# Part of a running sum in a feed-forward product goes from VectorE to ScalarE and GpSimd

## The diff under test

In the blocks 1, 3, ..., 13 of every batch element, `z_bank[0]` is no longer scaled and added by VectorE. ScalarE copies it with its scale into a new buffer `z_part` (two slots), and GpSimd adds that to `z_sum[:, 0, :]`. VectorE keeps c = 1 in all blocks, and c = 0 in the even blocks and block 15. ScalarE's step of block f stands in its list in block f + 2, behind the activation and ahead of the steps for the next element's `h`; GpSimd's stands behind its `a` step. The semaphore counts are adapted.

```diff
+        z_part = sb("z_part", [P, 2, SEQ])
...
+        def by_gpsimd(f, c):
+            return c == 0 and f % 2 == 1 and f < NF - 1
+        def vector_sums(b, f, c):
+            order = [(n, m) for n in range(NF) for m in range(NS) if not by_gpsimd(n, m)]
+            return b * len(order) + (order.index((f, c)) + 1)
+        SIDE_SUMS = NF // 2 - 1
...
+            def add_z(b, f):
+                if exists(b) and by_gpsimd(f, 0):
+                    pool.wait_ge(z_scaled, b * SIDE_SUMS + (f // 2 + 1))
+                    pool.wait_ge(z_summed, vector_sums(b, f - 1, 0))
+                    nc.gpsimd.tensor_tensor(z_sum[:, 0, :], z_sum[:, 0, :], z_part[:, f // 2 % 2, :],
+                                            ALU.add).then_inc(z_added, 1)
...
                     a_los(*back(b, f, 1))
+                    add_z(*back(b, f, 2))
...
+            def scale_z(b, f):
+                if exists(b) and by_gpsimd(f, 0):
+                    act.wait_ge(z_full, (b * NF + f) * NS + 1)
+                    wait(act, z_added, b * SIDE_SUMS + (f // 2 - 1))
+                    nc.scalar.activation(z_part[:, f // 2 % 2, :], z_bank[0][:, :], ACT.Copy,
+                                         scale=s2_col[:, 0, f:f + 1]).then_inc(z_scaled, 1)
...
                     activate(*back(b, f, 1))
+                    scale_z(*back(b, f, 2))
                     if f in NEXT_H and NEXT_H[f] in H_EARLY:
                         scale_h(b + 1, NEXT_H[f])
                         h_his(b + 1, 1 - par, NEXT_H[f])
...
                     for c in range(NS):
+                        if by_gpsimd(f, c):
+                            continue
                         dve.wait_ge(z_full, n * NS + (c + 1))
                         if f:
-                            dve.wait_ge(z_summed, (n - 1) * NS + (c + 1))
+                            if by_gpsimd(f - 1, c):
+                                dve.wait_ge(z_added, b * SIDE_SUMS + f // 2)
+                            else:
+                                dve.wait_ge(z_summed, vector_sums(b, f - 1, c))
...
                     if n_is_later(b, f):
-                        pe.wait_ge(z_summed, (n - 1) * NS + (c + 1))
+                        before = back(b, f, 1)
+                        if by_gpsimd(before[1], c):
+                            pe.wait_ge(z_scaled, before[0] * SIDE_SUMS + (before[1] // 2 + 1))
+                        else:
+                            pe.wait_ge(z_summed, vector_sums(*before, c))
```

More of the change, by code:

```diff
@@ L1232, in feed_forward @@
         acc_full, z_full, out_ready = sem("acc_full"), sem("z_full"), sem("out_ready")
-        z_summed, z_turned = sem("z_summed"), sem("z_turned")
+        z_scaled, z_added, z_summed, z_turned = (sem(n) for n in ("z_scaled", "z_added", "z_summed", "z_turned"))
         block = ctx.enter_context(nc.Block())
@@ L1592, in turn_z @@
                     group_used(*used, c)
-                    pe.wait_ge(z_summed, (b * NF + NF - 1) * NS + (c + 1))
+                    pe.wait_ge(z_summed, vector_sums(b, NF - 1, c))
                     for t in range(TT):
```

## The program it belongs to

```python
residual = x
h = (x - mu) * rsqrt(var + EPS) * ln_gamma + ln_beta
w1 = (fc1_q - 128).reshape(4, 128, 2048) * fc1_scales[:, None, :]     # 512 x 2048
y = silu(h @ w1 + fc1_bias)
w2 = (fc2_q - 128).reshape(16, 128, 512) * fc2_scales[:, None, :]     # 2048 x 512
z = y @ w2 + fc2_bias
out = residual + 0.5 * z
```

## The kernel as it stood

| what | value |
| --- | --- |
| median of three runs | 2116.9 us |
| the profiled execution | 2111.01 us, span 2109.1 us |
| TensorE matmuls busy, whole span | 1981.1 us (94%) |
| VectorE busy | 1767.9 us (84%) |
| ScalarE busy | 1155.3 us (55%) |
| GpSimd busy | 787.1 us (37%) |
| 1300 to 1500 us: TensorE, VectorE, ScalarE, GpSimd | 197.34, 179.11, 102.95, 84.70 us of 200 |
| 900 to 950 us (first batch element): VectorE | 49.93 us of 50 |

### One profiled run, no edit

How to read it: one execution, slowest core, us unless ns; L and a number is a source line. 1 busy time by engine, 2 the same in 40 slices (tenths; PEclk the granted TensorE clock), 3 DMA queues, 4 the chain that set the end, 5 groups by cost and what they waited for, 6 DMA issues and landing times.

```text
span 2109.1 us, 35893 instructions
## 1 busy us (share of the span) xinstructions
PE 1981.1 (94%) x10836; PEld 1668.6 (79%) x10836; DVE 1767.9 (84%) x2616; ACT 1155.3 (55%) x2504; POOL 787.1 (37%) x633
## 2 busy tenths in 40 slices
PE   7779999999999999787999999999999999999998
PEld 6567888888888888576788888888888888888887
DVE  3488888888888887597889888889889898898887
ACT  3377666666766666354445544544554455455443
POOL 1023333233323333364344434434443443344342
PEclk9889999999999999899999999999999999999999
DMA  9712332322222313430110111011001101100100
GB/s 220 175 40 60 98 100 82 87 80 75 80 75 87 108 56 109 132 101 14 41 41 3 39 42 41 2 41 41 13 29 41 42 1 41 42 11 31 41 21 21
DMA packets 150677, 126.57 MB, mean 60 GB/s; under 512 B 89264, under 2 KB 106032, under 8 KB 150528
## 3 DMA queue, kind: packets, MB, share of 16 engines
q1 hardware_dynamic: 150528, 124.68, 20.1%
HBM read 81.00 MB, written 43.65 MB: 59 GB/s over the span
## 4 chain that ended last, share of the span: by engine, by line
PE 37%; DVE 11%; issue 4%; DMA 3%; ACT 1%; SPq 1%; DVEq 0%; POOL 0%; POOLq 0%; ACTq 0%
PE acc L1563 12%; PE g_bank L1546 8%; PE g_bank L1549 7%; DVE y L1436 7%; PE z_bank L1580 4%; PE z_bank L1583 4%; DVE z_sum L1447 3%; DMA x<-x_kept_dram 2%; PE g_bank L1522 1%; DMA out_x<-x 1%; ACT y L1371 1%; SPq L1274 1%; DVE stats L1076 1%; DVE x L1468 0%; DVE mv L1085 0%
## 5 line engine op out<-in xcount | busy, mean ns | idle before, releaser
L1436 DVE SCALAR_TENSOR_TENSOR y<-g_bank,s_col,y 128x512 f32<-128x512 f32 x768 | 575.0, 749 | 79.8 <-ACT y L1371 39.2
L1317 POOL TENSOR_TENSOR a<-y,a 128x512 fp32r<-128x512 f32 x256 | 331.4, 1295 | 562.1 <-ACT y L1380 562.1
L1371 ACT ACTIVATE y<-g_bank,b_col,s_col 128x512 f32<-128x512 f32 x256 | 198.9, 777 | 479.2 <-PE g_bank L1549 477.5
L1546 PE MATMUL g_bank<-hT,w 128*128 128x512 f32 x1024 | 419.1, 409 | 31.7 <-issue 17.9
L1563 PEld LDWEIGHTS acc<-w,a 128*128 128x128 f32 x3072 | 400.4, 189 | 20.9 <-POOL a L1317 0.8
L1563 PE MATMUL acc<-w,a 128*128 128x256 f32 x3072 | 412.1, 284 | 0.4 <-POOL a L1317 0.4
L1549 PE MATMUL g_bank<-hT,w 128*128 128x512 f32 x1024 | 406.7, 397 | 0.0
L1447 DVE SCALAR_TENSOR_TENSOR z_sum<-z_bank,s_col,z_sum 128x512 f32<-128x512 f32 x480 | 336.4, 742 | 21.2 <-PE z_bank L1583 19.1
L589 POOL TENSOR_TENSOR prob<-prob,inv 128x1232 f32<-128x1232 f32 x64 | 144.1, 2252 | 433.1 <-DVE inv L771 433.1
L1546 PEld LDWEIGHTS g_bank<-hT,w 128*128 128x128 f32 x1024 | 193.9, 189 | 111.4 <-DVE y L1436 30.9
L651 ACT ACTIVATE prob<-prob,neg_peak 128x77 f32<-128x77 f32 x1024 | 274.8, 355 | 2.2 <-DVE neg_peak L763 2.2
(11 more groups left out here) (103 smaller groups left out, 2693.8 us busy)
## 6 DMA issues: line engine op xcount, KB each, us to landing
x_sb<-in_x SPq DMA_DIRECT2D x16, 1024.0 KB, 5.6
res<-in_x SPq DMA_DIRECT2D x64, 256.0 KB, 3.1
x_kept_dram<-res SPq DMA_DIRECT2D x64, 256.0 KB, 2.0
x<-x_kept_dram SPq DMA_DIRECT2D x16, 1024.0 KB, 5.2
out_x<-x SPq DMA_DIRECT2D x64, 256.0 KB, 2.4
k_kept_dram<-k_out SPq DMA_DIRECT2D x32, 154.0 KB, 5.9
k_diag<-k_kept_dram SPq DMA_DIRECT2D x64, 77.0 KB, 3.2
v_kept_dram<-v_out SPq DMA_DIRECT2D x9, 512.0 KB, 2.7
```

Of the source, the lines that this page charges most:

```text
L1317: nc.gpsimd.tensor_tensor(a[:, f % 2, LO, :], y[:, f % 2, :], a[:, f % 2, HI, :].bitcast(F32), ALU.subtract).then_inc(a_lo, 1)
L1371: nc.scalar.activation(y[:, f % 2, :], g_bank[0][:, :], ACT.Identity, scale=s1_col[:, 0, f:f + 1], bias=b1_col[:, f:f + 1]).then_inc(y_beg ...
L1436: nc.vector.scalar_tensor_tensor(out=y[:, f % 2, :], in0=g_bank[k][:, :], scalar=s1_col[:, k, f:f + 1], in1=y[:, f % 2, :], op0=ALU.mult, ...
L1546: nc.tensor.matmul(g_bank[k][:, :], w[f][:, hi], hT[par][:, HI, k, :], start=True, stop=False)
```

## On the chip

Change in run time: +0.98%.

The kernel with the change takes 2136.98 us (median of 5 runs, 2129.84 to 2141.27) against 2116.14 us before on the same chip: ratio 1.0098, 95% interval 1.0075 to 1.0121. It is slower by about 1%, 21 us. In a second comparison, on another chip, the ratio was 1.0115 (1.0097 to 1.0134).

A forecast was written before the change was run, and what follows sets the result against it. TensorE was taken as the feed-forward limit, VectorE close behind. Per element 1.6 us lost against 1.1 won, 0.5 x 15 = 8 us slower, less 4 in the first element: 2121 us, between 2106 and 2135.

The forecast's parts named there:

- Element 0: First batch element, VectorE busy 49.93 of 50 us: moving sums off VectorE was to give back some 4 us more.
- ScalarE pays by its order: Scalings ahead of the next h rows (block 9) and h column (block 11): TensorE stalls 1.0 and 0.6 us, 1.6 per element.
- The relief: TensorE's waits for VectorE's y and z sums, 2.5 us per element: half reaches the matmuls, about 1.1 us comes back.
- The later elements together: The 15 elements after the first: 1.6 us lost against 1.1 won in each, 0.5 x 15 = 8 us slower.
- The sum: Whole kernel: 8 us slower, less 4 in the first element, giving 2121 us; slower had chance 0.46.

## Afterwards

### Why the prediction was right in direction and too small

The change costs 21 us because ScalarE's scaling of two of the seven sums stands ahead of steps that TensorE waits for, in each element that prepares a next one, and because in element 0 (the first batch element, where the weights are still being converted) GpSimd's added work holds up VectorE. Moving the sums of these two blocks alone (7 and 9, not in element 0) made the kernel slower by 1.17%, 24 us; moving the other five alone made it 0.21%, 5 us, faster.

- **Element 0: the step that failed.** The prediction took 4 us off for element 0, since VectorE's 49.93 busy us of 50 there were taken as work that a moved sum shortens. Element 0 lost 13.5 us instead (124.1 to 137.6; 136.4 in a trace from a second chip). By the times it lost 6 to 10 us: the whole change has the ratios 1.0098 and 1.0115 on two chips, the change without element 0 has 1.0069 on a third. The busy time was in part waiting: a conversion step of the weights that needs 0.41 us took up to 2.03 us already before the change, while a GpSimd instruction ran beside it. With the added work the three kinds of conversion steps took 10.4 us more, against 4.6 us given back by the moved sums; VectorE waited 4.6 us more for ScalarE's part of the weights, held behind the scaling; and GpSimd's last add stood ahead of the maximum whose result TensorE waits for behind element 0, so that this gap grew by 3.1 us. These parts overlap and are no split of the 13.5 us. In TensorE's own time it is 8.7 us more idle and 4.8 us more for the same matmuls, at a mean granted clock of 0.89 instead of 0.93. With the change kept out of element 0 that element took 125.9 us, so the loss is the change's. With the new steps put late in the lists it took 132.3 us, and with a GpSimd add of 8 columns instead of 512 it took 135.2 us, so neither the add's length nor the order is the whole of it.
- **ScalarE pays by its order: right in mechanism, too large.** The prediction had two stalls per element, of 1.0 and 0.6 us, from ScalarE's strict order: the scaling must wait for the z bank that it copies, and the normalised rows of the next element's h, y of the next block and a transposed column of h stand behind it in ScalarE's list. Both appeared at the places named: TensorE's matmuls stood idle 0.69 us for y, ahead of the transposes of h, and 0.61 us for the h column. They come in 14 of the 15 later elements, since the last prepares no next one: 18 us in all, where the prediction had 24. The first stall was taken too large in part because the scaling took 689 ns, not 777, and the h rows started 0.1 us before its recorded end.
- **The relief: right in sign, too large.** Forecast were 1.1 us per element, 16 us in 15, from half of the 2.5 us that weight loads had waited for VectorE (half would be 1.25; the 1.1 has no working). With 18 us of stalls and 9.7 us lost in all, the traces leave about 8 us of relief for seven sums. The five sums that cause no stall brought 7.6 us by the trace and 4.8 us by the times. The prediction let all of these waits go and half of them count. With the five sums moved alone the waits for y and z sums fell from 27.3 to 15.5 us in 800 us, 1.1 us per element, and 0.3 us (by the times) to 0.5 us (by the trace) of that came back.
- **The later elements together: near, in part by luck.** Forecast was a loss of 0.5 x 15 = 8 us; the traces have 9.7 us on one chip and 8.2 us on another. The two terms were too large by some 6 and 8 us, and the errors cancelled. By the times the loss is larger: with the change kept out of element 0 the kernel took 2120.87 us against 2107.69 before on the same chip, 13 us more (10 to 19 by the interval).
- **The sum.** Forecast were +8 and -4 us, together 4; the medians have 21. Most of the error of 17 us is that of element 0, 17.5 us by the traces and 10 to 14 by the times; the rest is the later elements. The two traces stand further apart, by 27.5 us, of which 4.3 us lie ahead of the part that the change touches, where the granted clock was 0.97 against 0.98.

The Trainium skill, "Perfetto Trace Analysis", section "Optimizing Scalar/DVE Operations", warns that moving work between VectorE and GpSimd might not help, since they share an SBUF read port. In element 0 the trace agrees, with 10.4 us lost for 4.6 gained; in the later elements, where steps that read PSUM make 618 of VectorE's 710 busy us between 1200 and 2000 us before the change, five moved sums helped.

What stays open: how the loss of element 0 splits between the adds, the shifted weight steps and the lower clock, since repairing either of the first two let the other collide; and why the times give more loss than the traces: 13 us against 8 to 10 for the later elements, 24 us against 18.5 for the two sums alone. The trace of before belongs to runs of 2116 us, the 13 and 24 us to two chips where that kernel took 2108 us and of which there is no trace of it.

### What to carry to other kernels

A step moved to an engine with idle time is put at a place in that engine's list, and everything behind it inherits its wait: look at what the new engine does next and who waits for that, place by place, rather than at its busy share. Moving five of the seven sums made this kernel faster, and the other two alone, even outside the first batch element, made it as slow as all seven everywhere. Before counting on a busy engine's relief, compare the shortest and the mean time of one of its instructions: where they differ, part of its busy time may be waiting for another engine. Here a step of 0.41 us at its shortest took 0.62 us in the mean of the first batch element, and 1.15 us once GpSimd had more to do.

### What the runs showed of the hardware

A VectorE step with two SBUF inputs of 128x256 took 0.41 us at its shortest and 2.02 us beside a GpSimd instruction of 2.12 us, ending 0.28 us behind it; a conversion of 128x768 integers took 0.54 us at its shortest and 1.32 us beside GpSimd's add. VectorE's sums that read PSUM kept a mean of 740 to 741 ns in element 0 in both kernels, while GpSimd's busy time there rose from 63.4 to 74.3 us. TensorE's matmuls of 128x512 took 0.63 us behind its idle gap of 12.5 us and 0.39 us some 6 us later; over element 0 the mean granted clock was 0.93 before and 0.89 after the change. A GpSimd add of 128x8 took 0.20 us, of 128x512 1.29 us.
